# Transposes ahead of probs x values in attention 2, and a values tile and a query tile moved at the entrance of attention 3

### What does this kernel compute?

```python
x = attn(ln(x, g1, b1), ln(x, g1, b1), Wq1, Wk1, Wv1, Wo1, bo1) + x   # 16 heads of 64
x = attn(ln(x, g2, b2), ctx, Wq2, Wk2, Wv2, Wo2, bo2) + x             # "b": 16 heads of 64
h = ln(x, g3, b3) @ Wp + bp
x = (h_a * gelu(h_gate)) @ Wf + bf + x                                # "c"
# "d": 16 heads of 16, q from x itself, scale 16 ** -0.5
q, k, v = x @ Wq + bq, ctx @ Wk + bk, ctx @ Wv + bv
out = softmax(q * scale @ k.T) @ v @ Wo + bo
out = out + gelu(ln(out) @ W1 + b1) @ W2 + b2                         # "e"
return x + out
```

### What does the change do?

On TensorE and ScalarE each step of attention b does the turn of step w-3 ahead of the heads of step w-4 (VectorE had them in this order already). At the entrance of attention d the sixth values tile moves from behind the first two query tiles into the gap ahead of them, on PSUM bank 2, in place of three of five fillers. The first scores' high products wait only for d_q_hi, the low ones for d_q_lo. Query tile 2 goes between scores 0 and scores 1, tile 3 behind scores 1; ScalarE rounds tile 2 ahead of the first exponentials and tile 3 in step 4, VectorE likewise spreads its low parts, and the fillers in steps 1 and 2 go from seven to one.

```diff
-DV_BANK = [2, 1, 0, 4, 5, 4]
+DV_BANK = [2, 1, 0, 4, 5, 2]
...
     if n == 5:
-        pe.wait_ge(k.ln_lo, 4 * B)
+        pe.wait_ge(k.c_gelu, HT)
...
     if t == 0 and half == 0:
-        pe.wait_ge(k.d_ql_done, m + 1)
+        pe.wait_ge(k.d_qh_done, m + 1)
     if w == 0:
         pe.wait_ge(k.c_hidden, HT)
     if w == 1:
-        pe.wait_ge(k.c_gelu, HT)
+        pe.wait_ge(k.d_v_out, NS * B)
...
     for p, x in enumerate((k.d_qh, k.d_ql)):
+        if p and t == 0 and half == 0:
+            pe.wait_ge(k.d_ql_done, m + 1)
         for j in (2 * half, 2 * half + 1):
...
     if w == 0:
         pe.wait_ge(k.pad3_set, 1)
-        pe.wait_ge(k.d_v_out, NS * B)
...
@@ tensor_program
     for w in range(B_STEPS):
+        if 3 <= w < B_STEPS - 1:
+            b_tensor_turn(nc, pe, k, w - 3)
         if 4 <= w < B_STEPS - 1:
             b_tensor_heads(nc, pe, k, w - 4)
-        if 3 <= w < B_STEPS - 1:
-            b_tensor_turn(nc, pe, k, w - 3)
         b_tensor_scores(nc, pe, k, w)
...
         norm_turn(nc, pe, k, 3, b)
-    keep_clock(nc, k, 6, 5)
+    d_tensor_values(nc, pe, k, 5)
+    keep_clock(nc, k, 6, 2)
     d_tensor_queries(nc, pe, k, 0)
     d_tensor_queries(nc, pe, k, 1)
-    d_tensor_values(nc, pe, k, 5)
     for w in range(D_STEPS):
         if w >= 3:
             d_tensor_turn(nc, pe, k, w - 3)
         d_tensor_scores(nc, pe, k, w)
+        if w < 2:
+            d_tensor_queries(nc, pe, k, w + 2)
         if w == 1:
-            d_tensor_queries(nc, pe, k, 2)
-            d_tensor_queries(nc, pe, k, 3)
-            keep_clock(nc, k, 5, 5)
-        if w == 2:
-            keep_clock(nc, k, 5, 2)
+            keep_clock(nc, k, 5, 1)
...
@@ scalar_program
     for w in range(B_STEPS):
+        if 3 <= w < B_STEPS - 1:
+            b_scalar_turned(nc, act, k, w - 3)
         if 4 <= w < B_STEPS - 1:
             b_scalar_heads(nc, act, k, w - 4)
-        if 3 <= w < B_STEPS - 1:
-            b_scalar_turned(nc, act, k, w - 3)
...
     norm_scalar(nc, act, k, 3, 0, B)
-    d_scalar_queries(nc, act, k, 0)
-    d_scalar_queries(nc, act, k, 1)
     d_scalar_values(nc, act, k, 5)
+    for m in range(3):
+        d_scalar_queries(nc, act, k, m)
     for w in range(D_STEPS):
-        if w == 1:
-            d_scalar_queries(nc, act, k, 2)
+        if w == 4:
             d_scalar_queries(nc, act, k, 3)
...
@@ vector_program
     d_vector_queries(nc, dve, k, 0)
-    d_vector_queries(nc, dve, k, 1)
     for w in range(D_STEPS):
         if w >= 3:
             d_vector_turned(nc, dve, k, w - 3)
         d_vector_maxima(nc, dve, k, w)
-        if w == 1:
-            d_vector_queries(nc, dve, k, 2)
+        if w < 2:
+            d_vector_queries(nc, dve, k, w + 1)
+        if w == 4:
             d_vector_queries(nc, dve, k, 3)
```

### What does the profiler show before the change?

How to read it: one execution, slowest core, us unless ns; L and a number is a source line. 1 busy time by engine, 2 the same in 40 slices (tenths; PEclk the granted TensorE clock), 3 DMA queues, 4 the chain that set the end, 5 groups by cost and what they waited for, 6 DMA issues and landing times.

```text
span 208.0 us, 4669 instructions; the slowest of 8 cores (207.0 to 208.0 us)
## 1 busy us (share of the span) xinstructions
PE 197.9 (95%) x1732; PEld 165.4 (80%) x1732; DVE 137.5 (66%) x299; ACT 142.4 (68%) x400; POOL 79.3 (38%) x69
## 2 busy tenths in 40 slices
PE   6799999999999999999999998899999999999994
PEld 6799878878878777787787888799887666778993
DVE  3575677723579989875959856634367888586532
ACT  2656898792668898886955765544549989568661
POOL 3205699686600846654401064200069700012200
PEclk9999999999999999999999999999999999999999
DMA  4999999962000005000002901320231000000001
GB/s 93 282 320 321 310 336 343 323 235 76 26 3 0 0 0 206 0 3 0 0 5 72 316 20 31 79 43 0 55 73 24 3 0 3 2 5 0 3 0 44
DMA packets 5426, 19.01 MB, mean 91 GB/s; under 512 B 1134, under 2 KB 1708, under 8 KB 4252
## 3 DMA queue, kind: packets, MB, share of 16 engines
q1 hardware_dynamic: 5404, 18.72, 29.3%
HBM read 16.93 MB, written 0.23 MB: 83 GB/s over the span
## 4 chain that ended last, share of the span: by engine, by line
PE 76%; ACT 6%; issue 6%; DVE 6%; DMA 2%; POOL 2%; SPq 1%; DVEq 0%; ACTq 0%; POOLq 0%
PE banks L237 16%; PE banks L223 10%; PE banks L228 9%; PE banks L224 9%; PE banks L809 5%; PE banks L795 5%; PE banks L781 4%; PE banks L631 3%; ACT d_probs L1248 3%; PE banks L1131 3%; DMA wq_raw<-in_wq 2%; PE banks L588 2%; PE banks L618 2%; PE banks L1163 2%; PE banks L604 2%
## 5 line engine op out<-in xcount | busy, mean ns | idle before, releaser
L277 POOL TENSOR_TENSOR ln_rstd<-ln_var_eps,minus_half 112x1 f32<-112x1 f32 (+1 forms) x7 | 4.2, 601 | 41.6 <-DVE ln_var_eps L263 41.5
L873 ACT ACTIVATE b_probs<-banks,b_neg_max 112x375 f32<-112x375 f32 x32 | 18.0, 572 | 2.8 <-DVE b_neg_max L861 2.6
L237 PE MATMUL banks<-ctxT,wk_hi 128*128 128x378 f32 x60 | 18.7, 366 | 0.3 <-ACT b_probs L873 0.3
L1248 ACT ACTIVATE d_probs<-banks,d_neg_max 112x375 f32<-112x375 f32 x32 | 18.1, 575 | 1.1 <-DVE d_neg_max L1236 1.1
L884 DVE TENSOR_SCALAR b_probs<-b_probs,b_rsums 112x375 f32<-112x375 f32 x32 | 17.1, 576 | 0.6
L237 PE MATMUL banks<-wv_hi,ctxT 128*126 128x512 f32 (+1 forms) x54 | 16.3, 362 | 0.0
L1236 DVE TENSOR_REDUCE d_neg_max<-banks 112x2 f32<-112x750 f32 x16 | 14.9, 937 | 0.7 <-PE banks L1131 0.4
L861 DVE TENSOR_REDUCE b_neg_max<-banks 112x2 f32<-112x750 f32 x16 | 14.9, 932 | 0.3 <-PE banks L781 0.3
L833 ACT ACTIVATE b_k_hi<-banks 128x378 fp32r<-128x378 f32 x16 | 7.8, 489 | 9.6 <-PE banks L237 9.6
L237 PE MATMUL banks<-ctxT,wk_lo 128*128 128x378 f32 x40 | 13.4, 335 | 0.0
L809 PE MATMUL banks<-b_probsT,b_v 126*64 126x112 f32 x192 | 12.7, 267 | 0.1
(11 more groups left out here) (175 smaller groups left out, 628.1 us busy)
## 6 DMA issues: line engine op xcount, KB each, us to landing
wp_raw<-in_wp SPq DMA_DIRECT2D x1, 2048.0 KB, 22.7
w_raw<-in_w SPq DMA_DIRECT2D x2, 1024.0 KB, 8.3
wk_raw<-in_wk SPq DMA_DIRECT2D x5, 256.0 KB, 5.7
wq_raw<-in_wq SPq DMA_DIRECT2D x4, 256.0 KB, 6.1
wv_raw<-in_wv SPq DMA_DIRECT2D x2, 512.0 KB, 8.6
wk_raw<-in_wk SPq DMA_DIRECT2D x1, 1024.0 KB, 13.5
wv_raw<-in_wv SPq DMA_DIRECT2D x1, 1024.0 KB, 18.6
wo<-in_wo SPq DMA_DIRECT2D x1, 1024.0 KB, 22.1
```

The costliest lines, as they stand in the source:

```text
L237: ins = nc.tensor.matmul(out, c if turned else w, w if turned else c, start=(i == 0), stop=(i == len(passes) - 1))
L873: nc.scalar.activation(k.b_P[:, 2 * (w % B_BUFS) + j, 0:S], k.bank[2 * p + j][0:N, 0:S], ACT.Exp, bias=k.b_nm[:, p, j:j + 1], accum_out=k. ...
L1248: nc.scalar.activation(k.d_P[:, i % 2, 2 * half + j, 0:S], k.bank[2 * half + j][0:N, 0:S], ACT.Exp, bias=k.d_nm[:, half, j:j + 1], accum_o ...
```

### What were the times without the change?

| what | number |
|---|---|
| median of 3 runs | 209.95 us (209.64 to 209.95) |
| the profiled execution | 210.11 us, span 208.0 us |
| TensorE (PE) busy | 197.9 us, 95% of the span |
| VectorE (DVE) / ScalarE (ACT) busy | 137.5 us (66%) / 142.4 us (68%) |
| chain that ended last | PE 76%, ACT 6%, issue 6%, DVE 6% |
| steps of attention b | about 58 to 125 us of the span |
| the last update of x before attention d | starts at 149.37 us |
| the 5 matmuls of the sixth values tile, in the chain | 0.59 us, from 153.53 us |
| 5 fillers after query tiles 2 and 3 | 1.28 us, from 156.03 us |
| granted clock of TensorE | 1.00 throughout |

### Faster or slower?

About level: a run takes 0.49% less time than it did.

The changed kernel took 209.21 us (median of 19 runs, 208.82 to 210.39) against 209.95 us before (median of 19 runs beside them). The medians lie 0.74 us apart. The ratio of the two sets of runs is 0.9951, with a 95% interval of 0.9933 to 0.9970: by it the change is 1.03 us faster, between 0.63 and 1.41 (209.95 times one minus the ratio and its ends). The granted clock of every core was 0.997 or more in all 19 runs.

A forecast was written before the change was run, and what follows sets the result against it. The prediction took attention b as bound by TensorE and the entrance of attention d as a chain of latencies. Its terms, 0.0 - 1.0 + 0.4 = -0.6 us, gave 209.3 us, 8 times in 10 between 208.5 and 210.2.

The forecast's parts named there:

- a risk to the clock: Whole kernel: the clock falling from its 1.00 with fewer fillers was called less likely, as real matmuls replace them; no size.
- Entrance, forecast -1.0: Entrance of attention d, a chain of latencies: exponentials of step 2 at about 158.15 us instead of 159.16, 1.0 us earlier.
- the start of the first scores: Entrance of attention d: high products start near 153.35 us instead of 154.05, 0.7 us; about 0.2 at scores 0's end.
- the forecast had 7.1: Entrance of attention d: scores 2 were to start at about 156.5 us instead of 157.25.
- ScalarE's order: Entrance of attention d: rounding query tiles 2 and 3 (0.78 us) no longer stands between the first and second exponentials.
- Give-back in step 4, forecast +0.4: Attention d, step 4: rounding tile 3 there costs ScalarE 0.39 us, counted as +0.4 us.
- almost without a break: Attention d from the exponentials of step 2: ScalarE works nearly continuously, so tile 3's 0.39 us is given back.
- Attention 2, forecast 0.0: Attention b, bound by TensorE: swapping heads and turn moves work without removing any, so 0.0 us.
- There is no wait to take away: Attention b: heads (0.73 us) and turn (0.72 us) run end to end, so the swap gains 0.0 us.
- the rival that I named: Attention b: weight loads overlap less well, 0.15 us in each of 11 steps, +1.65, 211.0 us; chance of slower overall 0.13.
- the slack that I gave them: Attention b: copies out of PSUM moved earlier or later have slack, some 9 us to spare on VectorE and ScalarE.

### Why was the prediction right, and where its terms were off?

The forecast was 0.6 us faster, 209.3 us, as the sum of 0.0 in attention 2 (b), -1.0 at the entrance of attention 3 (d) and +0.4 given back in its step 4. Measured were 209.21 us and a ratio of 0.9951 (0.9933 to 0.9970), 1.03 us. The direction, the time and the place of the larger part were right. No term of the sum had its size right: by stages of the profiles, means of the eight cores, they were -0.24, -0.65 and 0.0, together -0.89. The median span over all cores and runs fell from 207.3 to 206.4 us, which agrees. That the sum came near is in part luck: the entrance was taken 0.35 us too large, which offset about half of the 0.24 us missing in attention 2 and the 0.4 us that was never given back.

**The main cause** is the entrance of attention 3: from the update of x ahead of it to the exponentials of its step 2 it takes 9.14 us instead of 9.79 (means of the eight cores). Changed alone in the old kernel, the entrance gave the same (9.14 us, core span 206.7 against 207.3). It is made of parts that pay more together than apart. Cutting the seven filler matmuls to one in the old kernel gave 0.22 us there. Starting the first scores early (values tile in the gap, high part first, VectorE's first maximum ahead of the second low part) with the old fillers and the old place of query tiles 2 and 3 brought the first exponentials forward by 0.35 us, but those of step 2 came 0.43 us later than in the old kernel. With both changed, tile 2 between the scores, and ScalarE's rounding still as before, step 2 was 0.56 us ahead of the old kernel. The early start puts tile 3 behind a VectorE maximum, and the five fillers behind it in TensorE's list then start at 7.09 us instead of 6.66, with scores 2 right behind them. How much of the 0.99 us between these last two kernels belongs to the fillers and how much to the place of tile 2 wasn't measured. The forecast had the fillers only as a risk to the clock, not as something that scores 2 wait behind.

**Entrance, forecast -1.0, measured -0.65.** The term was too large. The values tile in the gap cost nothing (the first d_q_hi starts 3.52 us behind the update of x in both kernels), and the start of the first scores was right: they start on the high part as soon as it is there (0.56 us behind the start of its rounding instead of 1.16). Scores 2 came 7.53 us behind the update of x (149.19 to 156.72), where the forecast had 7.1 (156.5 less 149.37). What I had left out is the wait of TensorE's query tile 3 for VectorE: 0.34 us of idle time at 155.51 us, since VectorE's low part of tile 1 now stands behind the first maximum.

**ScalarE's order** was the reason that I gave most room, as the rounding of tiles 2 and 3 (0.78 us) stood between the first two exponentials. With that order of ScalarE and VectorE put back alone, step 2 came 0.09 us later (9.23 us instead of 9.14). Tile 2's rounding ahead of the exponentials holds them up by 0.23 us, so it is moved along the path rather than taken off it.

**Give-back in step 4, forecast +0.4, measured 0.0.** From the exponentials of step 2 to the first update of y both kernels take 24.13 us, though ScalarE now rounds tile 3 (0.47 us) in between. ScalarE's timeline before shows the room, a wait of 0.32 us for TensorE ahead of the copy for step 3, and then the same copy after, without a wait:

```profile
163.66 0.45 ACT L1259 ACTIVATE d_probsT<-banks 126x336 f32<-126x336 f32 x1 [0.32 <-PE banks L1145]
164.00 0.57 ACT L1248 ACTIVATE d_probs<-banks,d_neg_max 112x375 f32<-112x375 f32 x1
```

```profile
160.87 0.47 ACT L1224 ACTIVATE d_q_hi<-banks,bq_scaled 128x224 fp32r<-128x224 f32 x1
...
162.83 0.45 ACT L1260 ACTIVATE d_probsT<-banks 126x336 f32<-126x336 f32 x1
163.18 0.57 ACT L1249 ACTIVATE d_probs<-banks,d_neg_max 112x375 f32<-112x375 f32 x1
```

The exponentials of step 5 are 0.82 us ahead (164.00 to 163.18), about as far as those of step 2 (0.84). By means over the cores, those of step 4 start 3.20 us behind those of step 2 instead of 2.96, and those of step 5 start 4.85 us behind them in both kernels. That ScalarE works "almost without a break" from step 2 on was the step that failed: from step 3 on a loop through TensorE (scores, probs x values, transposes, then ScalarE's copy and exponentials) sets the pace, and ScalarE has a short wait in every second step (0.32 to 0.38 us).

**Attention 2, forecast 0.0, measured -0.24.** "There is no wait to take away" was wrong, because what can be saved isn't a wait on a semaphore: it is at the seams between kinds of matmul. With the swap on TensorE and ScalarE made alone in the old kernel, the stage took 67.35 us instead of 67.60. The weight loads and matmuls around one seam, in step 9, before and then after (start, us, engine, line, operation, idle before):

```profile
87.50 0.19 PEld L237 LDWEIGHTS banks<-wv_lo,ctxT 128*126 128x126 f32 x1
87.73 0.40 PE L237 MATMUL banks<-wv_lo,ctxT 128*126 128x512 f32 x1
88.05 0.58 PEld L809 LDWEIGHTS banks<-b_probsT,b_v 126*64 126x64 f32 x12 [0.37 <-issue]
88.78 0.58 PEld L795 LDWEIGHTS banks<-ident,b_probs 112*126 112x126 f32 x6
89.51 0.43 PE L781 MATMUL banks<-b_k_hi,b_q_hi 64*112 64x378 f32 x2
```

```profile
87.32 0.19 PEld L237 LDWEIGHTS banks<-wv_lo,ctxT 128*126 128x126 f32 x1
87.55 0.39 PE L237 MATMUL banks<-wv_lo,ctxT 128*126 128x512 f32 x1
87.55 0.76 PEld L795 LDWEIGHTS banks<-ident,b_probs 112*126 112x126 f32 x6
88.44 0.58 PEld L809 LDWEIGHTS banks<-b_probsT,b_v 126*64 126x64 f32 x12
89.17 0.42 PE L781 MATMUL banks<-b_k_hi,b_q_hi 64*112 64x378 f32 x2
```

Before, the first weights of probs x values are loaded only 0.55 us behind the load ahead of them; after, those of the transposes come 0.23 us behind it, as the last matmul starts (87.55). From the start of that last matmul to the scores it was 1.78 us (87.73 to 89.51) and is 1.62 (87.55 to 89.17): 0.16 us less at this seam, where the rival that I named had 0.15 us more in each step: it had the size, with the wrong sign. The Trainium skill, "TensorE: Matmul & The Clock Gate", section "Step-by-step: what each phase is for", says that TensorE pulls a weight load ahead of matmuls in flight when the row groups don't conflict or the load goes to the background buffer; the trace agrees for the transposes (0.23 us) and doesn't show it for probs x values (0.55 us).

Not every step keeps this. By means over the cores the seam is 0.14 to 0.15 us shorter in nine of steps 4 to 14, but 0.22 us longer in steps 8 and 12, where TensorE comes to the scores before ScalarE has copied the values. The scores of step 8, before and then after:

```profile
85.13 0.42 PE L781 MATMUL banks<-b_k_hi,b_q_hi 64*112 64x378 f32 x2 [0.30 <-ACT b_v L845]
```

```profile
84.94 0.43 PE L781 MATMUL banks<-b_k_hi,b_q_hi 64*112 64x378 f32 x2 [0.64 <-ACT b_v L845]
```

So the copies didn't have the slack that I gave them. By step 13 the maximum came 0.58 us earlier (mean of the cores), less than half of what the nine seams add up to (some 1.3 us); what else took from it wasn't traced. By step 14 only 0.23 was left. There VectorE stands 0.63 us before its copy of the heads, since ScalarE's copy stands behind its exponentials and, by the new order, behind the copy of the transposes:

```profile
111.96 0.46 ACT L894 ACTIVATE b_probsT<-banks 126x336 f32<-126x336 f32 x1
112.29 0.28 ACT L908 ACTIVATE b_oT_hi<-banks 128x112 fp32r<-128x112 f32 x1
```

```profile
112.60 0.27 DVE L913 TENSOR_TENSOR b_oT_lo<-banks,b_oT_hi 128x112 fp32r<-128x112 f32 x1 [0.63 <-ACT b_oT_hi L908]
```

That this place takes 0.35 us back is read from the trace and wasn't tested alone. Putting ScalarE's old order back in all steps, with TensorE's kept swapped, doesn't recover it: attention 2 then takes 67.70 us, 0.34 more, as ScalarE waits 7.0 us instead of 3.3 for a product that TensorE makes last. Old order in the last step alone wasn't tried.

**The clock** didn't fall, as forecast: it was 0.997 or more on every core in 19 runs. But fewer fillers are a real risk: cutting the same fillers in the old kernel, without the new places of the real matmuls, cost it the clock on one to four cores in four runs of five.

### What carries over to other kernels?

A filler, an early start and an engine's order at the entrance of a stage have to be judged together: an earlier first result can make the stage later when it pushes another piece behind it and fixed fillers follow that piece. Where TensorE runs end to end, look at the weight loads between kinds of matmul; an order that sets a kind whose load is hidden behind the long matmuls gave 0.16 us at a seam here, of which 0.24 us was left over the whole stage, and only with ScalarE's copies in the same order: with TensorE's order alone the stage got 0.10 us longer. Replacing fillers with real matmuls kept the clock here, and leaving them out didn't.

### What did the runs show of the hardware that I had not expected?

- With one filler instead of seven in the old kernel, TensorE had idle gaps of 0.60 and 0.38 us ahead of scores 2 and 3 of attention 3 and was busy for 1.34 of 2.00 us (156 to 158 us). On the core of the profile that lost it, the granted clock then fell from 1.00 to 0.50, the lower of its two levels (1.2 of 2.4 GHz); the 0.74 of the stretch in which it fell is a mean of the two. It stayed there for some 24 us, and the way from the exponentials of step 2 to the first update of y took 33.69 us instead of 24.12. The other seven cores had the same gaps, 0.60 and 0.37 us, in the same execution and kept 1.00, so the gaps alone don't decide it. Over the runs, one to four cores in four of five lost the clock; with the seven fillers none did in the 13 runs beside them. The Trainium skill, "TensorE: Matmul & The Clock Gate", section "What's actually happening", says that a monitor sets the ratio by how busy the array has been and that it has two states; the 0.50 and 1.00 here agree.
- In the changed kernel TensorE is busy for 6.39 of 6.50 us in the same place (152 to 158.5 us; 5.52 in the kernel of the point above) with one filler in steps 1 and 2 instead of seven, and keeps the clock. Its longest idle gap up to scores 4 is 0.40 us, ahead of scores 4. That the shorter gaps are why it keeps the clock is likely but wasn't tested.
- The slowest core of eight hides small gains. With attention 2's swap alone the ratio was 0.9996 (0.9975 to 1.0018), while its stage was 0.24 us shorter and the median core span 0.2 us shorter.
